# State-space scan: drive read from PSUM, decay kept in SBUF, two ring banks, fills of two sequences, scans of 256 columns

## The diff under test

The norm of all sequences becomes a stage of its own ahead of the tiles (`scan_norm`), which stores the normed rows in DRAM; tiles fetch them from there. In the tiles the drive stays in PSUM (four banks) and is scanned there, with no copy; the decay is written to SBUF, eight slots deep. A fill makes four states for two sequences, and the scans go through halves of 256 columns. `diag` is built by DMA: B is written with a pitch of 33 rows into zeroed DRAM and read back as diagonals. The ring has two banks, one for each direction. The sum over states is made by transposes that add up in PSUM, with `D*u` as a matmul of the same sum; the gate moves from GpSimd to VectorE, the gated rows are turned back, and both directions are projected in one group. dt's bias is a row of the matmul. The order of the weight loads changes too.

```diff
+def scan_norm(nc, S, xn_rows):
+    xc, sq = sb("xc", [P, 3, CHUNK, D]), sb("sq", [P, 2, CHUNK, D])        # CHUNK is 16 sequences
...
+                    for s in range(CHUNKS + 2): center(s); variance(s - 1); scaled(s - 2)      # VectorE
...
+                        nc.gpsimd.tensor_tensor(rstd[:, s % 3, :], var[:, s % 3, :], half[:, :], ALU.pow)
+                        nc.gpsimd.tensor_tensor(chunk(h, s - 1), chunk(h, s - 1), xn[:, (s - 1) % 3, :, :], ALU.add)
...
-    RING = 8
-    LAG = 4
+    RING = 16
+    DEEP = 8
+    LAG = 8
...
-        drive_ps, decay_ps = ps("drive_ps", [P, P // BLK, COLS]), ps("decay_ps", [P, 2, G, T])
-        y_ps, ring_ps = ps("y_ps", [P, COLS]), ps("ring_ps", [P, COLS])
+        decays = sb("decays", [P, DEEP, G, T])
+        drive_ps, y_ps = ps("drive_ps", [P, BLKS, COLS]), ps("y_ps", [P, 2, COLS])
+        ring0, ring1 = ps("ring0", [P, COLS]), ps("ring1", [P, COLS])
...
+                nc.vector.memset(state[:], 0.0).then_inc(zeros_set, 1)
+                nc.vector.memset(decays[:], 0.0)
...
+                def spread_blocks(n, k):                                     # SyncE, 1 MB for each direction
+                    sp.wait_ge(blocks_written, 16 * G * (n + 1))
+                    wait_reuse(sp, filled, QUADS * (n * 2 + k - 1))
+                    for g in range(G):
+                        src = blocks[k, :, g, 0:BLK * BLK * NST].rearrange("b (j w) -> j b w", w=BLK * NST)
+                        sp.dma_start(diag[g * BLK:(g + 1) * BLK, k, :, :, :].rearrange("p b j s -> p b (j s)"), src).then_inc(diag_in[k], 16)
...
-                    nc.vector.tensor_tensor(diag[:, k, :, :, :].rearrange("p g s j -> p (g s) j"), bc(ring_ps[:, 0:G * NST], BLK),
-                                            mid(S["G_eye"][:, :], G * NST), ALU.mult).then_inc(diag_ready, 1)
...
-                    if slot % HALF == 0:
-                        dve.wait_ge(drive_copied, m + HALF)
-                    dve.wait_ge(decay_ready, m + 1)
-                    wait_reuse(dve, summed, m - RING + 1)
-                    nc.vector.tensor_tensor_scan(state[:, slot % RING, :], decay_ps[:, slot % 2, :, :].rearrange("p g t -> p (g t)"),
-                                                 drive[:, slot // HALF % 2, slot % HALF, :, :, :].rearrange("p g b t -> p (g b t)"),
-                                                 0.0, ALU.mult, ALU.add).then_inc(scanned, 1)
+                    if i == 0:
+                        dve.wait_ge(filled, (n * QUADS + quad) * 2 + side + 1)
+                    if side == 0:
+                        dve.wait_ge(decay_ready, m + 1)
+                        wait_reuse(dve, summed, m - RING + 1)
+                    here = slice(side * SPAN, (side + 1) * SPAN)
+                    fed = drive_ps[:, :, :].rearrange("p g (t s) -> p (g t) s", s=QUAD)[:, here, i]
+                    nc.vector.tensor_tensor_scan(state[:, slot % RING, here], decays[:, slot % DEEP, :, :].rearrange("p g t -> p (g t)")[:, here], fed,
+                                                 0.0, ALU.mult, ALU.add).then_inc(scanned, 1)
...
+                        for i in range(2):
+                            scan(j // QUAD * QUAD + j % 2 * 2 + i, j % QUAD // 2, n)
...
-                def copy_drive(half, pair, b, n):
...
-                    nc.scalar.copy(dst, src).then_inc(drive_copied, 1)
...
-                    for g in (2 * pair, 2 * pair + 1):
-                        for b in range(P // BLK):
-                            rows = slice(b * BLK, (b + 1) * BLK)
-                            ins = nc.tensor.matmul(drive_ps[:, b, (g % 2) * HALF * BLK:(g % 2 + 1) * HALF * BLK], duT[rows, k, g, :],
-                                                   diag[rows, k, g, side * HALF:(side + 1) * HALF, :].rearrange("p s j -> p (s j)"), start=True, stop=True)
+                    wait_reuse(pe, scanned, n * (2 * SLOTS) + (quad - 1) * 2 * QUAD + QUAD * (side + 1))
+                    for b in range(BLKS):
+                        for g in (2 * side, 2 * side + 1):
+                            rows = slice(g * BLK, (g + 1) * BLK)
+                            ins = nc.tensor.matmul(drive_ps[:, g, b * P:(b + 1) * P].rearrange("p (j s) -> p j s", s=QUAD), duT[rows, k, b, :],
+                                                   diag[rows, k, b, :, part * QUAD:(part + 1) * QUAD], start=True, stop=True)
...
-                    nc.tensor.matmul(y_ps[:, :], ident[:, :], state[:, slot % RING, :], start=(s == 0), stop=(s == NST - 1)).then_inc(summed, 1)
+                    for g in range(G):
+                        ins = nc.tensor.matmul(y_ps[:, k, g * P:(g + 1) * P], state[:, slot % RING, g * P:(g + 1) * P], ident[:, :], start=False,
+                                               stop=(s == NST - 1 and g == G - 1), is_transpose=True)
```

More of the change, by code:

```diff
@@ L2015 @@
 BLK = 32
+BLKS = P // BLK
 HALF = NST // 2
 QUAD = 4
+LOW = 2 * NST + RANK
 def constants_G(c):
-    c["block_eye"] = np.tile(np.eye(BLK, dtype=np.float32), (P // BLK, 1))
+    pass
 def loads_G(nc, S, A, sb, load, zeroed):
-    load(sb("G_eye", [P, BLK])[:, :], A["block_eye"][:, :])
     for k, c in enumerate(DIRS):
@@ L2050, in loads_G, with sb, chunk, _ @@
         load(sb("G_out" + c, [P, D])[:, :], A[q + "out_w"][:, :])
+def scan_norm(nc, S, xn_rows):
+    h = S["h"]
+    with ExitStack() as ctx:
+        def sb(name, shape):
+            return ctx.enter_context(nc.sbuf_tensor(f"G_{name}", shape, F32))
+        sem = ctx.enter_context(semaphores(nc, "Gn"))
+        xc, sq = sb("xc", [P, 3, CHUNK, D]), sb("sq", [P, 2, CHUNK, D])
+        total, total_sq, var, rstd = (sb(v, [P, 3, CHUNK]) for v in ("total", "total_sq", "var", "rstd"))
+        half, xn = sb("half", [P, CHUNK]), sb("xn_chunk", [P, 3, CHUNK, D])
+        total_ready, xc_ready, sq_ready, summed, var_ready, rstd_ready, xn_ready, half_set, added = map(
+            sem, "total_ready xc_ready sq_ready summed var_ready rstd_ready xn_ready half_set added".split())
+        stored = [sem(f"stored{k}") for k in range(3)]
+        def chunk(t, n):
+            return t[:, n * CHUNK:(n + 1) * CHUNK, :]
+        with nc.Block() as block:
+            @block.vector
+            def _(dve):
+                nc.vector.memset(half[:, :], -0.5).then_inc(half_set, 1)
+                def center(n):
+                    nc.vector.tensor_reduce(total[:, n % 3, :], chunk(h, n), X, ALU.add).then_inc(total_ready, 1)
+                    dve.wait_ge(total_ready, n + 1)
+                    wait_reuse(dve, xn_ready, n - 2)
+                    nc.vector.scalar_tensor_tensor(out=xc[:, n % 3, :, :], in0=bc(total[:, n % 3, :], D), scalar=-1.0 / D, in1=chunk(h, n),
+                                                   op0=ALU.mult, op1=ALU.add).then_inc(xc_ready, 1)
+                def variance(n):
+                    dve.wait_ge(sq_ready, n + 1)
+                    nc.vector.tensor_reduce(total_sq[:, n % 3, :], sq[:, n % 2, :, :], X, ALU.add).then_inc(summed, 1)
+                    dve.wait_ge(summed, n + 1)
+                    nc.vector.tensor_scalar(var[:, n % 3, :], total_sq[:, n % 3, :], 1.0 / D, EPS, ALU.mult, ALU.add).then_inc(var_ready, 1)
+                def scaled(n):
+                    dve.wait_ge(rstd_ready, n + 1)
+                    wait_reuse(dve, added, n - 2)
+                    wait_reuse(dve, stored[n % 3], 16 * (n // 3))
+                    nc.vector.tensor_tensor(xn[:, n % 3, :, :], xc[:, n % 3, :, :], bc(rstd[:, n % 3, :], D), ALU.mult).then_inc(xn_ready, 1)
+                for s in range(CHUNKS + 2):
+                    if s < CHUNKS:
+                        center(s)
+                    if 0 <= s - 1 < CHUNKS:
+                        variance(s - 1)
+                    if 0 <= s - 2 < CHUNKS:
+                        scaled(s - 2)
+            @block.gpsimd
+            def _(pool):
+                pool.wait_ge(half_set, 1)
+                for s in range(CHUNKS + 1):
+                    if s < CHUNKS:
+                        pool.wait_ge(var_ready, s + 1)
+                        nc.gpsimd.tensor_tensor(rstd[:, s % 3, :], var[:, s % 3, :], half[:, :], ALU.pow).then_inc(rstd_ready, 1)
+                    if s >= 1:
+                        pool.wait_ge(xn_ready, s)
+                        nc.gpsimd.tensor_tensor(chunk(h, s - 1), chunk(h, s - 1), xn[:, (s - 1) % 3, :, :], ALU.add).then_inc(added, 1)
+                pool.wait_ge(added, CHUNKS)
+            @block.sync
+            def _(sp):
+                for n in range(CHUNKS):
+                    sp.wait_ge(xn_ready, n + 1)
+                    sp.dma_start(chunk(xn_rows, n), xn[:, n % 3, :, :]).then_inc(stored[n % 3], 16)
+                for k in range(3):
+                    sp.wait_ge(stored[k], 16 * len(range(k, CHUNKS, 3)))
+            @block.scalar
+            def _(act):
+                for n in range(CHUNKS):
+                    act.wait_ge(xc_ready, n + 1)
+                    wait_reuse(act, summed, n - 1)
```

(205 more changed lines are left out.)

431 lines of the change are left out of this document (159 added, 272 removed).

## The program it belongs to

```python
xin, z = split(x @ in_w.T)                     # 2 x 128 channels
u  = silu(causal_conv4(xin) + conv_b)
dt_low, B, C = split(u @ xproj_w.T)            # 4, 16, 16
dt = softplus(dt_low @ dt_w.T + dt_b)
A  = -exp(A_log)                               # 128 x 16
def step(h, (dt_t, B_t, C_t, u_t)):            # h: sequences x 128 x 16, over 128 tokens
    h = exp(dt_t * A) * h + dt_t * B_t * u_t   # decay * h + drive
    return h, einsum('bdn,bn->bd', h, C_t)
y = (scan(step) + D * u) * silu(z)
out = y @ out_w.T
```

## The kernel as it stood

| | before |
|---|---|
| time, median of 3 runs | 4911.02 us (4908.84 to 4918.0) |
| profiled execution: its time, its span | 4892.69 us, 4891.0 us |
| mean granted clock of TensorE | 0.939 |
| scans: count, first and last start | 1024, 2424.4 to 4485.2 us |
| setup of the block, until the first scan | about 2363 to 2424 us |
| busy in the whole span: PE, DVE, ACT, POOL | 83%, 68%, 59%, 52% |
| one reading of C for four slots | 1024 KB, 4.6 us from issue to landing |
| DMA in 2500 to 3500 us | 0.35 busy, 130 GB/s |
| VectorE's norm steps inside a tile, 128x256 each: centring, scaling | 2935 ns, 1494 ns |
| the same two steps in the first tile, when GpSimd does not run | 0.42 us, 0.42 us |
| GpSimd's small steps inside a tile | seven to nine operations of 1.26 to 1.35 us |

### Profiler output for the unedited kernel

One profiled execution on the slowest core, in us unless ns is written; L12 is line 12 of the kernel. 1 busy time (PEld: TensorE's weight loads), 2 busy tenths in 40 slices (PEclk: granted clock), 3 DMA queues, 4 the chain that ended last, 5 costly groups with the idle time before them and its releaser, 6 DMA issues. The chain is left out here.

```text
span 4891.0 us, 81756 instructions
## 1 busy us (share of the span) xinstructions
PE 4080.1 (83%) x27034; PEld 1924.3 (39%) x27034; DVE 3312.2 (68%) x4287; ACT 2874.9 (59%) x4538; POOL 2539.4 (52%) x2197
## 2 busy tenths in 40 slices
PE   5898888788887799788698888888888888897797
PEld 3466222344444222356333333333333333333232
DVE  3434666577776677565488888888888888887332
ACT  2332555466666344335477777777777777775354
POOL 7511000255555111235388888888888888887100
PEclk9998999899999899889799999999999999998899
DMA  3000000000000000000033333333333333332001
GB/s 79 15 1 10 22 0 0 5 2 2 2 2 2 1 0 0 0 0 0 27 135 128 128 130 130 136 132 130 130 130 121 130 131 138 130 130 104 0 0 35
DMA packets 79229, 293.22 MB, mean 60 GB/s; under 512 B 37386, under 2 KB 41876, under 8 KB 46100
## 3 DMA queue, kind: packets, MB, share of 16 engines
q1 hardware_dynamic: 74900, 286.16, 16.1%
q0 software_dynamic: 4096, 4.20, 0.4%
HBM read 284.04 MB, written 6.29 MB: 59 GB/s over the span
## 5 line engine op out<-in xcount | busy, mean ns | idle before, releaser
L2337 POOL TENSOR_TENSOR G_state<-G_state,G_c_wide 128x512 f32<-128x512 f32 x1024 | 1294.3, 1281 | 372.8 <-DVE G_state L2248 364.8
L2248 DVE TENSOR_TENSOR_SCAN G_state<-G_decay_ps,G_drive 128x512 f32<-128x512 f32 x1024 | 1200.3, 1206 | 140.5 <-ACT G_decay_ps L2426 139.8
L2577 PE MATMUL G_y_ps<-G_state,ident 128*128 128x512 f32 x2048 | 1088.6, 638 | 17.7 <-DVE G_mixed L2231 17.2
L2438 ACT COPY G_drive<-G_drive_ps 128x512 f32<-128x512 f32 x1024 | 597.9, 584 | 185.7 <-PE G_drive_ps L2567 103.5
L2577 PEld LDWEIGHTS G_y_ps<-G_state,ident 128*128 128x128 f32 x2048 | 344.7, 194 | 452.8 <-issue 336.7
L2567 PE MATMUL G_drive_ps<-G_diag,G_duT 32*128 32x256 f32 x4096 | 321.8, 432 | 173.9 <-ACT G_drive L2438 173.0
L2426 ACT ACTIVATE G_decay_ps<-G_dt,G_af 128x508 f32<-128x508 f32 x512 | 351.6, 687 | 115.7 <-DVE G_state L2248 89.1
L2426 ACT ACTIVATE G_decay_ps<-G_dt,G_ab 128x508 f32<-128x508 f32 x512 | 354.3, 692 | 71.9 <-DVE G_state L2248 71.9
L2567 PEld LDWEIGHTS G_drive_ps<-G_diag,G_duT 32*128 32x128 f32 x4096 | 199.1, 198 | 387.0 <-ACT G_drive L2438 370.7
L1226 POOL TENSOR_TENSOR C_e<-C_e 128x512 f32<-128x512 f32 x128 | 162.6, 1270 | 262.9 <-ACT C_e L1286 262.9
L869 DVE TENSOR_TENSOR L0m_hid<-L0m_hid,L0m_cw_ps 128x1024 f32<-128x1024 f32 x128 | 156.1, 1220 | 134.4 <-PE L0m_cw_ps L1008 106.2
(11 more groups left out here) (437 smaller groups left out, 8061.5 us busy)
## 6 DMA issues: line engine op xcount, KB each, us to landing
G_c_wide<-G_c_rows SPq DMA_DIRECT2D x256, 1024.0 KB, 4.6
h<-in_positions_dram SPq DMA_DIRECT2D x1, 4096.0 KB, 12.6
out_dram<-h SPq DMA_DIRECT2D x1, 4096.0 KB, 20.7
As_rows<-in_L_tok_W_dram,A_ids POOLq DMA_INDIRECT x128, 2.4
G_c_rows<-G_low SPq DMA_DIRECT2D x64, 32.0 KB, 4.4
L_ffn_w<-in_L_ffn_W_dram SPq DMA_DIRECT2D x6, 256.0 KB
C_alibi<-in_alibi_dram SPq DMA_DIRECT2D x1, 464.0 KB, 3.1
H_w<-in_L_ffn_W_dram SPq DMA_DIRECT2D x2, 128.0 KB
```

The lines of the kernel that those rows point to most:

```text
L2248: nc.vector.tensor_tensor_scan(state[:, slot % RING, :], decay_ps[:, slot % 2, :, :].rearrange("p g t -> p (g t)"), drive[:, slot // HALF ...
L2337: nc.gpsimd.tensor_tensor(here, here, c_wide[:, slot // QUAD % 2, slot % QUAD, :], ALU.mult).then_inc(weighted, 1)
L2438: nc.scalar.copy(dst, src).then_inc(drive_copied, 1)
L2577: nc.tensor.matmul(y_ps[:, :], ident[:, :], state[:, slot % RING, :], start=(s == 0), stop=(s == NST - 1)).then_inc(summed, 1)
```

## A guess before measuring

Three joined engines near 50 us were to make a tile of about 55 us: 300 us off over 32 tiles, against about 50 us norm, 11 us memsets and 5 us for B; net 235 us off, 4675 us, between 4590 and 4790.

## Timing with the edit

New time over old: 1.1905, so slower.

The kernel got slower: 5845.19 us (median of 4 runs, 5836.95 to 5852.6) against 4909.93 us (median of 4, 4901.42 to 4918.0), a ratio of 1.1905 (95% interval 1.1878 to 1.1931), 935 us more. The page after, its first line, TensorE's granted clock in 40 slices (in tenths) and the costliest groups.

What follows compares the result with a forecast made beforehand.

Steps and rivals of the forecast that it cites:

- the drive copies: ScalarE in the scan: 32 copies of 0.58 us a tile go, so it drops well below the other engines.
- the builds of `diag`: VectorE in the scan: two builds of 2.27 us each go from its work in a tile.
- with decays eight slots deep the decay wait goes: Scan: the wait of scans for ScalarE's decays vanishes through the deeper buffer; no separate size given.
- The sum of busy times: Scan tile: three engines near 50 us, still joined, make a tile of about 55 us instead of 64.4.
- The rival named in the forecast: VectorE's scan: strided PSUM read, 1.1 us a half instead of 0.67, kernel about 5380 us; any slowdown 0.08.
- The norm stage, the memsets and the way of B through DRAM: Ahead of the first scan: added costs of about 50 us, some 11 us and 5 us respectively.
- GpSimd's product: GpSimd in the scan: 32 products of 1.28 us stay, 41 us of its 49 us a tile.
- its sum over states: TensorE in the scan: falls from about 0.9 to 0.5 us a slot, read from four transposes.
- its fills: TensorE in the scan: on two row groups instead of four, grow from 0.27 to perhaps 0.45 us.
- the second fixed part of the halved scans: VectorE's scan: about 0.14 us more, a slot from 1.21 to about 1.35 us, 43 us a tile.

## Looking back

### Why the prediction was wrong

The forecast was 4675 us, 235 us less than before: 9.4 us off each of 32 tiles, since the drive copies, the builds of `diag` and the wait for decays were to go, less 66 us for what comes ahead of the first scan. Measured were 935 us more than before.

**The main cause.** ScalarE's order holds the decays behind small steps of the next tile that wait for TensorE, and with the drive scanned in PSUM this closes a circle. By the code, VectorE's new order wants the fourth decay of each four slots two of its slots sooner; TensorE's fill waits for that scan directly, since the drive is scanned in the PSUM bank that the fill writes; TensorE's small product waits in line behind the fill and the work after it; ScalarE's small step waits for the product, and the next decays stand behind the step. A tile took 92.1 us where it had taken 64.4. Writing the decays four slots earlier in ScalarE's program, with nothing else changed, took the kernel from 5845 to 4828 us, and VectorE's wait for decays from 1412 to 52 us. In the changed kernel 1207 of these 1412 us fell on the fourth decay of a four; moving only every fourth decay ahead of one small step took it to 5030 us. The circle is made of work as well as of waits: while ScalarE waited for products, 1760 us in all, TensorE was busy in 1675 us. The Trainium skill states, in "TensorE: Matmul & The Clock Gate", section "Architectural detail: the array is 16x 32x32, not 1x 128x128", that ScalarE and VectorE are strictly first in, first out. The trace agrees: ScalarE sat 9.2 us before the copy of the turned rows and wrote four decays right after it.

**The step that failed** is "with decays eight slots deep the decay wait goes". VectorE's wait for decays did not go but rose, from 140 us in the kernel before to 1412 us. The buffer got eight slots, but the program still wrote decay j in slot j, behind the small steps of slots up to j - 1. Room for eight is no lead of eight; with a lead of one, two and four slots the kernel took 4889, 4801 and 4828 us. The sum of busy times (TensorE 51, VectorE 50, GpSimd 49 us a tile) left 4 us a tile for the waits between them, and the forecast had considered neither where a decay stands in ScalarE's order nor what the fill now waits for.

**The clock.** The forecast took TensorE's costs at the clock of before, 0.97. In the changed kernel 0.72 was granted, and a fill (16 records of the trace) took 1.16 us in some places and 2.08 us in others, the latter for instance after 5.3 us of waiting for a scan. The circle lengthened the waits and the slower clock lengthened TensorE's part of the circle: TensorE was busy 72 us a tile, and 54 us once the decays were ahead. The clock came back to 0.90 with the same matmuls, so these alone do not set it to 0.72. Of the 31.7 us a tile that moving the decays took away, TensorE's busy time gave 18 and its idle time 13; how much of the 885 us the clock alone took was not measured.

**A rival from the pages.** "TensorE: Matmul & The Clock Gate" of the Trainium skill, section "Part 4: PE-mode transpose", states that transposes don't count toward the full clock as other matmuls do. By that rule the change, which sums the states by transposes, would have lowered the clock by itself. The runs don't bear it out as the cause: with the same transposes the clock was 0.90 once the decays were ahead, and with 2880 of the 4096 left out it fell, from 0.72 to 0.56 and, with the decays ahead, from 0.90 to 0.62. Why 0.90 and not the 0.97 of before is open.

**The rival named in the forecast** for a slower kernel was a slow strided PSUM read in the scan, 1.1 us a half. It did not happen: a half took 0.67 us, as the sum had it. The kernel got slower in a way that the forecast did not name.

**The other terms.** The norm stage, the memsets and the way of B through DRAM were put at 66 us; the first scan came 60 us later. GpSimd's product stayed 1.28 us. With the circle cut the tile was 60.4 us, where 55 was forecast, and TensorE was busy 54 us of it, where 51 was. By busy time a slot, its sum over states went from 1.06 to 0.60 us (forecast 0.9 to 0.5) and its fills from 0.31 to 0.62 us (forecast 0.27 to 0.45), so the fills were put too low. VectorE was busy 44 us, not 50, and GpSimd 47 us, not 49: the second fixed part of the halved scans was put at 0.14 us a slot, and all scans together took 1221 us where the whole ones had taken 1200 us, 0.02 us a slot. A part of the rest of the tile are stops of TensorE inside fills, 124 us in all, 3.9 us a tile, that the profile ascribes to no engine. So the gain that the forecast counted on is there, but smaller: with the decays ahead the kernel is 80 us, 1.5%, faster than before (4828 against 4908 us).

**What stays open.** The reordered scans and the fill that waits for them directly both belong to the circle by the code; no run undid one of them alone, and which of the two the circle needs is argued, not shown. What the runs show is that it opens when the decays are moved.

### What to carry to other kernels

When a copy between two engines is taken out, list what each remaining instruction now waits for and where it stands in its engine's own order, and look for a circle; a sum of busy times can't show one. A deeper buffer gives slack only if the writer's program runs ahead in it: put the write that the critical engine reads some slots ahead of steps that wait for others. When an engine is waited for while it is busy 36% of the time, look at its order, at what stands ahead of the awaited write and what that waits for, before its speed.

### What the runs showed of the hardware that was not expected

- Less work on TensorE made the kernel slower: 2880 of the 4096 transposes left out, with the decays ahead, gave 5101 us in place of 4828 us at a clock of 0.62 in place of 0.90, though PE's busy share was the highest of all runs, 1640 of 1800 us.
- So a busy PE said little of the work done. The Trainium skill's "Perfetto Trace Analysis", section "Identifying the Most-Contended Engine", calls matmul busy time a poor measure of how near the engine is to its limit; the trace agrees here.
- With the decays ahead, TensorE stopped inside a fill for up to 7.4 us with no engine behind it in the profile, near the head of a round of two tiles. In the kernel before, no matmul of the scan waits in this way, and no weight load over 1.5 us; its instruction queues moved 1.90 and 0.96 MB where those of the changed kernel moved 4.19 and 0.47 MB. That the longer program is the reason is only argued, and one row speaks against length alone: with the decays in their old places, the same matmuls and the same 4.19 and 0.47 MB, the longest such stop of a matmul is 1.7 us (of a weight load 5.6 us), though the waits for scans may hide longer ones there.
- A scan of 256 columns that reads its drive from PSUM with a stride of four words took 0.66 us, one of 512 columns with its decay read from PSUM 1.21 us: no price for the stride shows. By these durations halving costs 0.06 us a half, but the records of neighbouring scans overlap: eight halves in a row took 4.82 us, and by the busy time of all scans halving costs 0.01 us a half.
